# FFN loop: mix and mask diagonals and expert rows laid out by DMA through DRAM

### Which function is being tuned?

```python
def _L0_ffn_ref(x, Wq, Wk, Wv, Ws, Wd, Wo):      # x: (32, 56, 128)
    H, DH, E, K = (16, 64, 8, 2)
    q = jnp.einsum('btc,hdc->bhtd', x, Wq)
    k = jnp.einsum('btc,hdc->bhtd', x, Wk)
    gate_v = jnp.einsum('btc,hec->bthe', x, Ws)
    w, sel = jax.lax.top_k(gate_v, K)
    mix_v = jnp.einsum('bthk,bthke->bthe', jax.nn.sigmoid(w), jax.nn.one_hot(sel, E, dtype=x.dtype))
    proj_v = jnp.einsum('btc,edc->bted', x, Wv)
    v = jnp.einsum('bthe,bted->bhtd', mix_v, proj_v)
    scores = jnp.einsum('bhid,bhjd->bhij', q * DH ** (-0.5), k)
    attn = jnp.einsum('bhij,bhjd->bihd', jax.nn.softmax(scores, axis=-1), v)
    _, sel_o = jax.lax.top_k(jnp.einsum('btc,hec->bthe', x, Wd), K)
    mask_o = jax.nn.one_hot(sel_o, E, dtype=x.dtype).sum(axis=3)
    return jnp.einsum('bthe,bthd,efd->bthf', mask_o, attn, Wo).sum(axis=2)

x = x + cross_attention(layernorm(x), ctx, ctx)
x = x + _L0_ffn_ref(layernorm(x), ...)
```

### What was edited?

The mix diagonal, the mask diagonal and the rows of projections by expert and token are no longer built by the engines. Gates and projections are computed with the token on the partition (one product each), and mix, masks and projections are written by DMA in small blocks into three DRAM buffers, zeroed once, at addresses that place them on a diagonal; whole rows are then read back with plain loads into the place of the context ring. The values are made with eight token groups of 56 columns for each of the two sequences rather than with eight of 224. The shift of the scores is a VectorE subtraction, the exponential is one ScalarE instruction for a pair, and the row sums are one VectorE reduction. The transposes of the mix on TensorE and the diagonal products on VectorE are gone.

```diff
+        NT, TG = 2 * S, 14
+        MB, OB = 2 * H, HG * E
+        GV = TG * MB + MB
+        VROW, OROW, JROW = 8 * GV - MB, NQ * HALF * OB, 8 * 2 * DH
+        dv_dram = nc.dram_tensor("dv_dram", (P, VROW), F16).ap()
+        dm_dram = nc.dram_tensor("dm_dram", (P, OROW), F16).ap()
+        pj_dram = nc.dram_tensor("pj_dram", (P, JROW), F16).ap()
...
+        def dv(g, b, part, par):
+
+            of_g = dv_row[:, GV * g:GV * g + TG * MB].rearrange("p (t s a k) -> p t s a k", s=2, a=2, k=H // 2)
+            return of_g[:, S // 8 * b:S // 8 * (b + 1), part, par, :]
+
+        def mix_blocks():
+
+            return bass.AP(tensor=dv_dram.tensor, offset=0, ap=[[GV, NT], [16 * VROW, E], [1, MB]])
+
+        def mask_blocks(q):
+            return bass.AP(tensor=dm_dram.tensor, offset=q * HALF * OB, ap=[[OROW + OB, HALF], [32 * OROW, 4], [1, OB]])
+
+        def projected_blocks():
+            return bass.AP(tensor=pj_dram.tensor, offset=0, ap=[[2 * DH, NT], [16 * JROW, E], [1, 2 * DH]])
...
+            sp.wait_ge(c_zero, 18)
+            zeros = e_sb[:, :, :, :].rearrange("p k b j -> p (k b j)").bitcast(F16)
+            for rows, n in ((dv_dram, VROW), (dm_dram, OROW), (pj_dram, JROW)):
+                for at in range(0, n, 2 * K16 * 2 * SLOT):
+                    wide = min(n - at, 2 * K16 * 2 * SLOT)
+                    sp.dma_start(rows[:, at:at + wide], zeros[:, 0:wide]).then_inc(d_zero, 16)
...
+            def masks_and_mixes(i):
+
+                after(sp, f_mo, i + 1)
+                after(sp, d_dm, 16 * i)
+                for q in range(NQ):
+                    sp.dma_start(mask_blocks(q), chosen_o[HALF * q:HALF * q + HALF, :, :, :].rearrange("t h n e -> t h (n e)")).then_inc(d_dmw, 16)
+                after(sp, f_mix, i + 1)
+                after(sp, d_dv, 16 * i)
+                sp.dma_start(mix_blocks(), mixs[0:NT, :, :, :, :].rearrange("t e s a k -> t e (s a k)")).then_inc(d_mixw, 16)
+                sp.wait_ge(d_mixw, 16 * i + 16)
+                after(sp, f_vt, i)
+                sp.dma_start(dv_row, dv_dram[:, :]).then_inc(d_dv, 16)
+
+            def masks_back(i):
+
+                sp.wait_ge(d_dmw, 64 * i + 64)
+                after(sp, f_a, i)
+                sp.dma_start(dm_row, dm_dram[:, :]).then_inc(d_dm, 16)
+
+            def projections(i):
+
+                after(sp, f_pje, i + 1)
+                after(sp, f_pjl, i + 1)
+                after(sp, d_pj, 16 * i)
+                sp.dma_start(projected_blocks(), pjn[0:NT, :, :, :].rearrange("t e s d -> t e (s d)")).then_inc(d_pjw, 16)
+                sp.wait_ge(d_pjw, 16 * i + 16)
+                after(sp, f_vt, i)
+                sp.dma_start(pj_row, pj_dram[:, :]).then_inc(d_pj, 16)
...
+            for i in range(NP):
+                masks_and_mixes(i)
+                projections(i)
+                if i >= 2:
+                    result_out(i - 2)
+                masks_back(i)
...
+            def exponentials(i):
+
+                after(act, f_sub, i + 1)
+                after(act, f_et, i)
+                after(act, f_rs, i)
+                act.activation(e_sb[:, :, :, 0:S].rearrange("p k b j -> p b k j"), sh[:, :, :, :], ACT.Exp, scale=-1.0).then_inc(f_e, 1)
...
+                    act.copy(pjn[0:NT, :, 0, :], ps[0:NT, 3, :].rearrange("p (e d) -> p e d", d=DH)).then_inc(f_pje, 1)
...
+                after(dve, d_dmw, 64 * i)
+                dve.tensor_tensor(chosen_o[0:NT, :, :, :].rearrange("p h n e -> p n h e"),
+                                  oh1[0:NT, H:, :].rearrange("p (n h) e -> p n h e", n=HG),
+                                  oh2[0:NT, H:, :].rearrange("p (n h) e -> p n h e", n=HG), ALU.add).then_inc(f_mo, 1)
+                dve.tensor_tensor(chosen[0:NT, :, :], oh1[0:NT, 0:H, :], oh2[0:NT, 0:H, :], ALU.add).then_inc(f_mv, 1)
...
             def mixing(i):
 
                 after(dve, f_th, i + 1)
-                dve.wait_ge(f_mo, i + 1)
-                after(dve, f_tr, i)
-                dve.scalar_tensor_tensor(mix[:, :, :, :].rearrange("p q n e -> p (q n) e"), th[:, :, :], 1.0, chosen[:, 0:NQ * HG, :],
-                                         op0=ALU.add, op1=ALU.mult).then_inc(f_mix, 1)
+                dve.tensor_scalar(thp[0:NT, :, :], th[0:NT, :, :], 1.0, 0.5 * MIX_UP, ALU.add, ALU.mult).then_inc(f_thp, 1)
+                dve.wait_ge(f_thp, i + 1)
+                dve.wait_ge(f_mv, i + 1)
+                dve.tensor_tensor(mix[0:NT, :, :], thp[0:NT, :, :], chosen[0:NT, :, :], ALU.mult).then_inc(f_mxx, 1)
+                by_parity = lambda t: t[0:NT, :, :].rearrange("p (k a) e -> p a k e", a=2)
+                after(dve, d_mixw, 16 * i)
+                for a in range(2):
+                    dve.tensor_tensor(mixs[0:NT, :, 0, a, :].rearrange("p e k -> p k e"), by_parity(thp)[:, a, :, :],
+                                      by_parity(chosen)[:, a, :, :], ALU.mult).then_inc(f_mxx, 1)
+                dve.wait_ge(f_mxx, 3 * i + 3)
+                for a in range(2):
+                    last = dve.tensor_tensor(mixs[0:NT, :, 1, a, :].rearrange("p e k -> p k e"), by_parity(mix)[:, a, :, :],
+                                             mixs[0:NT, :, 0, a, :].rearrange("p e k -> p k e"), ALU.subtract)
+                last.then_inc(f_mix, 1)
...
-            def masks(i):
-
-                dve.wait_ge(f_mo, i + 1)
-                after(dve, f_a, i)
-                dve.tensor_tensor(dm[:, :, :, :, :].rearrange("p k r t j -> p (k r) t j"),
-                                  chosen[:, NQ * HG:, :].rearrange("p k (r j) -> p (k r) j", r=2).unsqueeze(2).broadcast_to((P, 2 * NQ * HG, HALF, E // 2)),
-                                  diag_e[:, :, :].unsqueeze(1).broadcast_to((P, 2 * NQ * HG, HALF, E // 2)), ALU.mult).then_inc(f_dm, 1)
+            def row_sums(i):
+
+                after(dve, f_e, i + 1)
+                dve.tensor_reduce(rs[:, :], e_sb[:, :, :, 0:S].rearrange("p k b j -> p (k b) j"), AX.X, ALU.add).then_inc(f_rs, 1)
...
-                    after(dve, f_tre, i + 1)
-                    dve.tensor_tensor(mixp[:, 1, :, :], ps[:, 2, 0:P].rearrange("p (q h) -> p q h", h=H), mixp[:, 0, :, :],
-                                      ALU.subtract).then_inc(f_ml, 1)
-                    for part in range(2):
-                        if part == 1:
-                            dve.wait_ge(f_ml, i + 1)
-                        last = dve.tensor_tensor(dv[:, part, :, :, :],
-                                                 mixp[:, part, :, :].unsqueeze(2).broadcast_to((P, 2 * NQ, HALF, H)),
-                                                 diag_h[:, :, :].unsqueeze(1).broadcast_to((P, 2 * NQ, HALF, H)), ALU.mult)
-                    last.then_inc(f_d, 1)
...
                     after(dve, f_s, i + 1)
-                    after(dve, f_e, 2 * i)
                     dve.tensor_reduce(smn[:, :], ps[:, 0:2, 0:8 * S].rearrange("p b (k j) -> p b k j", j=S), AX.X, ALU.min).then_inc(f_mx, 1)
+                    dve.wait_ge(f_mx, i + 1)
+                    after(dve, f_e, i)
+                    dve.tensor_tensor(sh[:, :, :, :], ps[:, 0:2, 0:8 * S].rearrange("p b (k j) -> p b k j", j=S),
+                                      smn[:, :].rearrange("p (b k) -> p b k", b=2).unsqueeze(3).broadcast_to((P, 2, K16, S)),
+                                      ALU.subtract).then_inc(f_sub, 1)
...
+                if front:
+                    row_sums(i)
...
-                for q in range(NQ):
-                    for h4 in range(4):
-                        last = pe.matmul(ps[32 * h4:32 * h4 + 32, 2, 64 * q:64 * q + 64], xnT[:, HALF * q:HALF * q + 32],
-                                         wg[:, h4, :, :, :].rearrange("p g n e -> p (g n e)"), start=True, stop=True)
-                last.then_inc(f_g, 1)
+                pe.matmul(ps[0:NT, 2, 0:2 * P], xnT[:, 0:NT], wg[:, :], start=True, stop=True).then_inc(f_g, 1)
...
-                    after(pe, f_d, i)
-                    after(pe, f_pjl, i)
-                    after(pe, f_pje, i)
+                    after(pe, d_dv, 16 * i)
+                    after(pe, d_pj, 16 * i)
                     after(pe, f_nrm, 2 * i - 2)
-                    for q in range(NQ):
-                        for k in (2 * q, 2 * q + 1):
-                            for a, b in ((0, 0), (0, 1), (1, 0)):
+                    for b in range(2):
+                        for g in range(8):
+                            for high, part in ((0, 0), (0, 1), (1, 0)):
 
                                 for par in range(2):
-                                    o = ps[DH * par:DH * par + DH, 6 + q // 2, 224 * (q % 2):224 * (q % 2) + 224].rearrange("p (t h) -> p t h", h=8)
-                                    last = pe.matmul(o, pj[:, a, k, :], dv[:, b, k, :, 8 * par:8 * par + 8],
-                                                     start=(k % 2 == 0 and a + b == 0), stop=(k % 2 == 1 and a == 1))
```

(102 more changed lines are left out.)

38 lines of the change are left out of this document (11 added, 27 removed).

### Where does the old version spend its time?

One profiled execution on the slowest core, in us unless ns is written; L12 is line 12 of the kernel. 1 busy time (PEld: TensorE's weight loads), 2 busy tenths in 40 slices (PEclk: granted clock), 3 DMA queues, 4 the chain that ended last, 5 costly groups with the idle time before them and its releaser, 6 DMA issues.

```text
span 466.7 us, 25753 instructions
## 1 busy us (share of the span) xinstructions
PE 411.9 (88%) x10859; PEld 357.9 (77%) x10859; DVE 395.6 (85%) x744; ACT 343.4 (74%) x941; POOL 133.5 (29%) x142
## 2 busy tenths in 40 slices
PE   1877989999999986578989999999999999999985
PEld 1666778888988975457878888788788878787874
DVE  5887788898998963668989999999999999999962
ACT  6576778888878744366877887788779878877872
POOL 7545779889888832000000000000000000000000
PEclk9999999999999998688999999999999999999999
DMA  7963866446541000000000000000000000000000
GB/s 169 365 212 102 247 201 219 167 150 216 173 153 49 1 4 1 1 1 3 4 8 0 5 5 5 0 5 5 0 5 5 5 0 5 5 2 3 8 8 13
DMA packets 18157, 29.51 MB, mean 63 GB/s; under 512 B 3016, under 2 KB 14024, under 8 KB 18120
## 3 DMA queue, kind: packets, MB, share of 16 engines
q1 hardware_dynamic: 18120, 28.97, 19.4%
HBM read 28.05 MB, written 0.92 MB: 62 GB/s over the span
## 4 chain that ended last, share of the span: by engine, by line
DVE 41%; PE 30%; issue 12%; ACT 12%; DMA 1%; SPq 1%; DVEq 1%; POOL 0%; ACTq 0%; POOLq 0%
DVE ctxf_all L964 8%; DVE ctxf_all L940 6%; PE ps L1065 5%; ACT pf L511 4%; DVE ah L992 4%; DVE attnf L975 4%; PE ps L1299 2%; PE ps L1098 2%; PE ps L1112 2%; PE ps L1114 2%; PE ps L1113 2%; PE ps L1080 2%; ACT p L514 2%; ACT ctxT L505 2%; DVE eq L894 1%
## 5 line engine op out<-in xcount | busy, mean ns | idle before, releaser
L617 ACT ACTIVATE e_sb<-ps,smn 128x56 f32<-128x56 f32 x256 | 76.2, 374 | 0.4 <-DVE smn L982 0.4
L617 ACT ACTIVATION_READ_ACCUMULATOR e_sb<-ps,smn 128x1 f32 x256 | 67.3, 275 | 0.0
L964 DVE TENSOR_TENSOR ctxf_all<-mixp,diag_h 128x3584 f16<-128x3584 f16 x32 | 63.2, 2017 | 0.0
L391 POOL TENSOR_TENSOR nat<-ctxf_all,nat 128x640 f16<-128x640 f32 x32 | 54.9, 1717 | 24.9 <-ACT nat L500 24.9
L1065 PE MATMUL ps<-ident,nat 128*128 128x128 f16 x768 | 57.1, 223 | 5.3 <-DVE ctxT L747 2.6
L397 POOL TENSOR_TENSOR p<-pf,p 128x672 f16<-128x672 f32 x32 | 55.2, 1726 | 18.5 <-ACT p L514 18.5
L1065 PEld LDWEIGHTS ps<-ident,nat 128*128 128x128 f16 x768 | 45.4, 100 | 8.2 <-issue 6.4
L500 ACT CAST nat<-ctxf_all 128x1536 f16<-128x1536 f32 x32 | 47.5, 1483 | 5.3 <-DMA ctxf_all<-in_ctx_dram 3.1
L747 DVE COPY ctxT<-ps 128x1024 f16<-128x1024 f16 x64 | 42.4, 681 | 2.4 <-PE ps L1065 2.3
L511 ACT ACTIVATE pf<-ps 128x672 f32<-128x672 f32 x32 | 23.7, 741 | 25.4 <-PE ps L1098 25.4
L1234 PE MATMUL ps<-xn,mT 128*128 128x112 f16 x256 | 41.8, 221 | 0.0
(11 more groups left out here) (173 smaller groups left out, 1228.4 us busy)
## 6 DMA issues: line engine op xcount, KB each, us to landing
ctxf_all<-in_ctx_dram SPq DMA_DIRECT2D x32, 704.0 KB
ctxf_all<-in_ctx_dram SPq DMA_DIRECT2D x32, 46.0 KB
x_all<-in_x_dram SPq DMA_DIRECT2D x4, 224.0 KB
out_dram<-y_all SPq DMA_DIRECT2D x32, 28.0 KB
ctxf_all<-in_ctx_dram SPq DMA_DIRECT2D x32, 18.0 KB
fwq_nat<-in_L_ffn_Wq_dram SPq DMA_DIRECT2D x1, 512.0 KB, 6.0
fwk_nat<-in_L_ffn_Wk_dram SPq DMA_DIRECT2D x1, 512.0 KB, 6.2
fwv_nat<-in_L_ffn_Wv_dram SPq DMA_DIRECT2D x1, 256.0 KB, 6.0
```

The source lines that it names most:

```text
L391: pool.tensor_tensor(nat[k][:, 1, 7 * C:], ctxf[k][:, 7 * C:], nat[k][:, 0, 7 * C:], ALU.subtract).then_inc(natlo2, 1)
L617: last = act.activation(e_sb[:, k, b, 0:S], ps[:, b, S * k:S * k + S], ACT.Exp, bias=smn[:, K16 * b + k:K16 * b + k + 1], scale=-1.0, accu ...
L964: last = dve.tensor_tensor(dv[:, part, :, :, :], mixp[:, part, :, :].unsqueeze(2).broadcast_to((P, 2 * NQ, HALF, H)), diag_h[:, :, :].unsq ...
```

### How long did it take before?

| what | value |
|---|---|
| time, median of 3 (range) | 469.38 us (469.25 to 469.58) |
| span of the profiled execution | 466.7 us |
| PE, DVE, ACT, POOL busy | 411.9, 395.6, 343.4, 133.5 us |
| busy in the stretch 330 to 340 us: PE, DVE, ACT | 9.66, 9.83, 7.71 us |
| granted TensorE clock in that stretch | 1.00 |
| chain that ended last | DVE 41%, PE 30%, issue 12%, ACT 12% |
| exponentials L617, x256: activation and accumulator read | 76.2 and 67.3 us |
| mix transposes L1299, one pass | 0.67 us |
| DMA in the FFN loop | 0 to 13 GB/s |
| DMA, best of 40 slices | 365 GB/s |

### What did the forecast say?

A loop through DRAM, 21.7 us of engine work plus 13.4 us of transfers over two passes, was taken to bound the kernel at about 17.5 us a pass. 469.4 + 21 + 4 gives about 494 us, range 470 to 522.

### What happened to the run time?

The kernel now needs 4.3% more time.

| what | before | after |
|---|---|---|
| time, median | 469.31 us (467.14 to 469.58, 4 runs) | 488.31 us (485.87 to 490.46, 4 runs) |
| ratio after to before, 95% interval | | 1.0432 (1.0384 to 1.0479) |
| span of the profiled execution | 466.7 us | 484.1 us |
| PE, DVE, ACT busy between 330 and 430 us | 96.31, 94.64, 78.64 us | 83.98, 76.43, 55.16 us |
| mean pass, third to fifteenth values product | 16.10 us | 16.90 us |

The kernel is 4.3% slower, although every engine has less to do in a pass. The 17.4 us between the two spans lie so, by the starts of the values product (L1262 before, L1315 after): 4.4 us up to the third of them (241.21 against 245.64), 9.6 in the next twelve passes (193.18 against 202.79), 3.6 in the pass ahead of the last (15.43 against 19.05), and 0.3 less behind it.

The account below looks back on a forecast made before the run.

Parts of the forecast that it names:

- a loop through DRAM of 35.1 us in two passes: Values product to mix, 21.7 us, plus four transfers, 13.4 us; together 35.1 us, spanning two passes.
- VectorE sets the old pass, and would need some 12.5 us: FFN loop: VectorE, busy some 9.5 of every 10 us, sets the 16.12 us pass; after the change some 12.5 us.
- By the engines alone the pass would be near 14 us: FFN loop without transfers: TensorE keeps about 14 us after losing the mix transposes, so a pass is near 14 us.
- its rival, 446 us with early transfers: Transfers overlap, landing in about 7 us; TensorE sets 14.3 us a pass, about 446 us. No separate chance given.
- From the values product to the mix 21.7 us: Product to scores' end 11.8 us less 1.3; then to mix 9.9 less 2.0 plus about 3.3: 21.7 us.
- Four dependent transfers in 13.4 us: SyncE's mix and projections writes and reads in series: 8 us landing, 3.4 us for 1.24 MB, 2 us small packets.
- The 2 us for small packets: In the DRAM transfers: an estimated 2 us for some 2,200 small packets.
- 17.5 us a pass and 21 us in all, 4 us at the ends: Pass 1.4 us longer, fifteen giving 21 us; first pass's transfer wait about 5 us more, less 1 at the end.
- Removed work on ScalarE: In one pass of the FFN loop, ScalarE's work falls by about 4 us.

### Why the time came out near the forecast, and what was wrong in the reasons

The forecast was 494 us (470 to 522), slower, for a loop through DRAM of 35.1 us in two passes. Measured were 488.31 us against 469.31, and the direction and the loop were right. But that loop was only one of two that set the time, and several terms were mis-sized. That the number came so close is in part luck.

**The main cause.** Two loops of nearly the same length, both over the old pass of 16.10 us, set the new pass of 16.90 us.

- The loop through DRAM: mix written, rows read back, projections written, rows read back, then the values product; 33.2 us in two passes (0.3 us of them a wait for the low half below). With the mix write made twice the kernel took 510.9 us, its pass 18.36 us.
- A loop of one pass between TensorE and VectorE. The second half of z, the product from which the scores are made, reuses the bank of the projections and waits until VectorE has taken their low f16 half. That instruction stands at the end of a stretch without a gap (minimum, shift, low half of the attention, row sums, top two, mixing, reciprocal), and the stretch can only begin with the scores, which need z. It takes 16.7 us: with the transfers made for the first pair alone the kernel still took 484.6 us with a pass of 16.68 us, and with the low half moved ahead of the mixing as well 462.9 us with 15.19 us. No run moved the low half with the transfers in place.

That both count is seen in the edits with all transfers in place: issuing the projections' write ahead of the mix read gave 487.8 us, splitting z around its wait 484.0, both 476.1. Either loop by itself gives about 484 us: 484.6 without the transfers, 484.0 with z split, where TensorE no longer stood ahead of z and stood 8.2 us instead of 5.7 for the transfers in six passes. So the loop that was forecast would have made the kernel slower alone, and the direction was no luck. The two loops come to 16.6 and 16.7 us a pass; what makes 16.90 of them is not shown. That the passes vary (16.57 to 17.33 us), so that now one and now the other ends last, would fit.

**What of the change made the second loop too long.** It took 5.97 us of diagonal products off VectorE in a pass and put 1.09 us of shift and 1.08 us of row sums on it. The diagonals of the mix had run while TensorE did z and attention, where VectorE now stands 3.06 us waiting; only the 2.0 us of the masks had lain between the scores and the low half. The shift, the row sums and about 1.4 us more of mixing steps all lie there, so that the stretch from the minimum to the low half grew from 10.5 to 12.3 us. So what was removed was mostly beside the new chain and what was added was on it. With the projections' write first and the sixteen exponentials back on ScalarE, without shift and row sums, the kernel took 465.1 us against 487.8 with the write first alone, and was 0.7% faster than the kernel before (ratio 0.9929, 0.989 to 0.9968). No run put the exponentials back with the transfers in the order of the change.

**VectorE sets the old pass, and would need some 12.5 us.** Right but for 0.4 us: it was busy 94.6% of the old loop, and without any transfers in the loop it was busy 77.3% of 16.68 us, 12.9 us.

**By the engines alone the pass would be near 14 us.** This step failed. The forecast added up TensorE's work and took that as the bound. TensorE was busy 13.8 us in a pass, but the shortest pass it reached was 15.19 us, because it stands 1.3 us in its own order for ScalarE and VectorE, and as the change had it the engines alone gave 16.68 us. The forecast looked for a loop through DRAM and for none between the engines. For the same reason its rival, 446 us with early transfers, was out of reach: without the transfers it was 484.6.

**From the values product to the mix 21.7 us.** Measured 22.6 us; right but for 0.9 us.

**Four dependent transfers in 13.4 us.** Too long by 3.0 us: 10.4 us measured. This is the term of the forecast loop that was mis-sized. It took the four one behind the other. But the projections' write waits for no landing of the mix read: it was issued 0.44 us behind it, and the two together had landed after 5.6 us (355.38 to 360.99). The mix write took 2.06 us and the read of the projections 2.62. The 2 us for small packets had no source, and no run shows them: the mix write with its 896 blocks of 64 bytes landed in 2.06 us, about the same as a 64 KB load (2.0), and the projections' write landed in 2.8 us when it was issued ahead of the read. The Trainium skill says in "DMA: Bandwidth & Descriptors", section "Anatomy of one DMA — SWDGE (gpsimd) path", of transfers issued by GpSimd, that most of the fixed cost of about 2 us is the receipt of the last byte, and that semaphores are waited for by the issuing sequencer, not by the DMA engines. For the size the trace agrees, with transfers issued by SyncE: the small mix write took 2.06 us, and SyncE issued each transfer that waited for a landing 0.02 us behind it. What part of the 2 us is the receipt no run here shows.

**17.5 us a pass and 21 us in all, 4 us at the ends.** The pass came out 0.6 us shorter (16.90, and 9.6 us in twelve passes). At the ends there were 7.8 us (17.4 less 9.6), not 4. Up to the third values product it was 4.4, of which 3.6 lay ahead of the first. There TensorE stood 2.33 us for the transfers, where the forecast had about 5, and ran the first scores in 3.21 us instead of 1.72. The granted clock from 200 to 204 us was 0.50 (1.2 GHz), and TensorE had stood 5.1 us until 197.9. Ahead of the last product it was 3.6 us, where the projections' write took 7.1 us from issue to landing; why a transfer is so slow there is open. Behind the last it was 0.3 us less, where the forecast took off 1. A pass too long and ends too short cancelled in part, which is why the total was only 5.7 us off.

**Removed work on ScalarE.** It fell from 78.6% to 55.2% busy, and no time came of it: the exponentials were in neither loop (copies and casts of ScalarE were). It was even paid for, since the shift and the row sums are what let ScalarE do one exponential in 0.95 us.

### What carries over to other kernels?

When a change takes a full engine's work away, the next bound need not be the sum of another engine's work. Follow each wait around until it returns to the same instruction one or more passes later, through the engines as well as through the transfers, and ask of every item whether it was in such a loop before and whether it is in one after. Two loops of equal length hide each other: an edit that shortens one of them measures little (here 0.6 and 4.3 us, together 12.2), so test by lengthening one, or by removing one wholly, and look which wait takes its place. The Trainium skill advises, in "Perfetto Trace Analysis", section "Optimization Strategies", to optimise those engines that block the matmul engine when it stands idle; here that held in a stricter form, as it was not VectorE's amount of work (77% busy) but the place of one 0.73 us instruction in its order that blocked.

Work moved from many instructions of an engine with room to one instruction of it plus help from another engine can cost more than it saves: here some 3.4 us of ScalarE in a pass (83.5% of 15.28 us with the sixteen exponentials, 55.6% of 16.83 without) were exchanged for 2.2 us of VectorE that lay on the loop.

### What did the runs show that was not expected?

- Traffic by itself cost next to nothing in the loop. With all the transfers and the projections' write issued first, so that TensorE did not wait for any, the pass was 16.83 us at 151 GB/s; with the same work of the engines and no transfers it was 16.68 us.
- A third loop lies some 0.5 us below the first: the rows of the masks are read back, the next masks are written only then, and the mix behind them. With the row sums taken one pass later the mix was ready at 351.03 us, but its write was issued at 351.50, right behind the last mask write.
- In all runs with transfers but two, the pass ahead of the last values product took 18.4 to 20.8 us. In the two with the projections' write first and VectorE's shift and row sums in place it took 16.5 and 16.0.
- A write of 896 blocks of 64 bytes lands in 2.06 us. A write of 224 KB issued 0.44 us behind a 952 KB read takes 5.17 us, ahead of the last values product 7.1 us, and 2.8 us when it is issued ahead of the read.
- From the third to the fifteenth values product the changed kernel's passes vary between 16.57 and 17.33 us, where those of the run without transfers keep within 16.55 and 16.77. With all the transfers but the write issued first, so that they are not waited for, they keep within 16.66 and 16.86: the jitter comes with the transfers only where they are in the loop that sets the pass.
